# Attention and expert block on one core: the opening merged into the generated order, contexts and block ends as two streams, one bank for the expert products of two tiles

### Which function is being tuned?

```python
mod = (_silu(L0_c) @ L0_wmod).reshape(L0_c.shape[0], 6, 1, -1)
sa, ca, ga, sb, cb, gb = (mod[:, 0], ..., mod[:, 5])
ga = (2 * (ga >= 0) - 1) * jnp.maximum(jnp.abs(ga), 0.25)      # gb alike
h = _layernorm(x) * (1 + ca) + sa
# attention: q, k, v = h @ W.T in 8 heads; softmax(mask(q k^T / 4)) v, causal
x = x + ga * _L0_attn_ref(h, Wq, Wk, Wv)
h = _layernorm(x) * (1 + cb) + sb
# experts: p = softmax(h gate_W^T); cnt of (p > 0.3) one-hot; scale = cnt * p
#          out = (sum_e scale_e * (h expert_W_e^T)) out_W^T
x = x + gb * _L0_ffn_ref(h, gate_W, expert_W, out_W)
```

### What does the change do?

The lead keeps only the loads. Its other steps become three streams that the string merges: L (statistics, weights, modulation, first two norms), K (constants made by GpSimd), W (the three warm stretches; the letter W stands only in the last characters of the new string). The stream E is split into C (contexts) and F (block ends). The expert products of a two-tile block take one PSUM bank and not two. Needs and waits are added for what the lead's order had guaranteed, three constants of the cost estimate differ, and the string is another.

```diff
@@ -76,7 +76,7 @@
 
 WARM_NS = 420
 DRAIN = 97
-LOAD = {"rows": 95, "full": 95, "columns": 25}
+LOAD = {"rows": 95, "full": 50, "columns": 35}
 FILL_TO_TAKE = 220
 TAKE_TO_FILL = {"act": 175, "vec": 145}
 ROWS_TO_SCORES = 1500
@@ -252,7 +252,7 @@
         w = GROUPS[s[1]][1] * P
         return [(s[2] // 2, 2 * (w / 2.4 + 15))], [("act", w * 0.833 + 38 + 106 * s[3])], 200
     if kind == "warm":
-        return [(None, WARM_NS * s[1])], [], 0
+        return [(None, WARM_NS * WARM[s[1]])], [], 0
 
     if kind in ("context", "context_t", "context_add", "max_t"):
         share = BLOCKS[s[1] // 2][1] / TG
@@ -286,7 +286,7 @@
         "context_add": (0, [("vec", 335) if kind == "context_add" and by_vec_add(s[1]) else ("pool", 620)], 100),
         "max_t": (0, [("vec", 130 / share), ("sp", 2400 / share)], ROWS_TO_SCORES),
         "context": (0, [("act", 465)], 200),
-        "context_t": (440, [("vec", 730)], 200), "logits": (900, [("vec", 340)], 300),
+        "context_t": (440, [("vec", 730)], 200), "logits": (300, [("vec", 340)], 300),
         "gate_shift": (0, [("act", 120)], 200), "gate": (0, [("vec", 110)], 100),
         "ffn": (1750, [("vec", 2150)], 200)}[kind]
     return [(None, pe * share)] if pe else [], [(engine, ns * share) for engine, ns in takers], passes
@@ -296,20 +296,21 @@
 
     batches = item_batches()
     maxima = [maxima_units(n) for n in range(NI)]
-    lead = [("loaded", g) for g in range(NG)] + [("warm", WARM[0]), ("spread_zeros",), ("half_rows", 0)]
-    lead += token_stats("stats", 0) + [("silu",)] + token_stats("stats", 1) + [("weights",), ("spread_rows",)]
-    lead += [("half_rows", 1), ("normalize", 0), ("modulation",), ("warm", WARM[1]), ("norm_t", 0), ("normalize", 1)]
-    lead += [("warm", WARM[2]), ("project", 0, 1), ("project", 0, 0), ("norm_t", 1)] + spreads(0)[:4]
-    ends = []
-    for n in range(NI):
-        ends += [("context", n), ("context_t", n), ("context_add", n)] + (finish(n // 2) if n % 2 else [])
+    lead = [("loaded", g) for g in range(NG)]
+    begin = [("tile_stats", "stats", 0), ("mean_var", "stats", 0), ("silu",), ("tile_stats", "stats", 1),
+             ("mean_var", "stats", 1), ("stats", 0), ("weights",), ("stats", 1), ("normalize", 0), ("modulation",),
+             ("norm_t", 0), ("normalize", 1), ("norm_t", 1)]
+    contexts = [(name, n) for n in range(NI) for name in ("context", "context_t", "context_add")]
     return lead, dict(
-        E=ends, X=[(name, n) for n in range(NI) for name in ("max_reduce", "max_high", "max_sum", "max_t")],
-        A=[("project", 1, 1), ("project", 1, 0)] + low_spreads(1)
+        L=begin, W=[("warm", k) for k in range(len(WARM))],
+        K=[("spread_zeros",), ("half_rows", 0), ("spread_rows",), ("half_rows", 1), ("value_zeros",)],
+        C=contexts, F=[s for k in range(NB) for s in finish(k)],
+        X=[(name, n) for n in range(NI) for name in ("max_reduce", "max_high", "max_sum", "max_t")],
+        A=[("project", 0, 1), ("project", 0, 0)] + low_spreads(0) + [("project", 1, 1), ("project", 1, 0)] + low_spreads(1)
         + [s for g in range(SPLIT_GROUPS, NG) for s in prepare(g)[1:4] + low_spreads(g)],
         B=[s for g in range(NG) for s in high_spreads(g)],
         T=[s for g in range(SPLIT_GROUPS, NG) for s in token_stats("stats", g) + [("normalize", g)]],
-        V=[("value_zeros",), ("gates",), ("scale_weights",), ("gated_weights",)] + [("values", g) for g in range(NG)] + [("expert_out",)],
+        V=[("gates",), ("scale_weights",), ("gated_weights",)] + [("values", g) for g in range(NG)] + [("expert_out",)],
         M=[m for n in range(NI) for m in maxima[n]],
         P=[("probs_v", k) for k in range(len(item_passes()))],
         S=[("scores", b, e) for b, (n, _) in enumerate(batches) for e in range(score_slots(n))])
@@ -323,7 +324,9 @@
     last_batch = {n: b for b, (n, _) in enumerate(batches)}
     needs = {("silu",): [("loaded", 0)], ("weights",): [("loaded", 1)], ("modulation",): [("silu",)], ("gates",): [("silu",)], ("scale_weights",): [("gates",)],
              ("gated_weights",): [("scale_weights",)], ("expert_out",): [("gated_weights",)],
-             ("norm2_t", 0): [("gated_weights",)]}
+             ("norm2_t", 0): [("gated_weights",)], ("half_rows", 0): [("spread_zeros",)],
+             ("spread_rows",): [("half_rows", 0)], ("half_rows", 1): [("spread_rows",)], ("value_zeros",): [("half_rows", 1)],
+             ("norm_t", 0): [("modulation",)]}
     for n in range(NI):
         if n % 2:
             needs[("ffn", n // 2)] = [("expert_out",)]
@@ -341,6 +344,7 @@
                 tile = BLOCKS[n // 2][0] + m[2]
                 needs[m] += [("spread", group_of(tile), pair, 0)]
                 needs[m] += [("spread", g, pair, 1) for g in groups_between(TG * m[4], min(TG * m[4] + TG - 1, tile))]
+            needs[m] += [("half_rows", 1)]
             needs[m] += [("max_reduce", n - 2)] if n >= 2 else []
     for chain in [[("context_add", 2 * k + 1)] + finish(k) for k in range(NB)] + [
             token_stats("stats", g) + prepare(g)[:2] for g in range(NG)]:
@@ -348,11 +352,11 @@
             needs[s] = needs.get(s, []) + [t]
     for g in range(NG):
         needs[("tile_stats", "stats", g)] = [("loaded", g)]
-        needs[("values", g)] = [("norm_t", g), ("gated_weights",)]
+        needs[("values", g)] = [("norm_t", g), ("gated_weights",), ("value_zeros",)]
         for qk in range(2):
-            needs[projection(g, qk)] = [("norm_t", g)] + ([("spread", g - 2, p, qk) for p in range(PAIRS)] if g >= 2 else [])
+            needs[projection(g, qk)] = [("norm_t", g), ("weights",)] + ([("spread", g - 2, p, qk) for p in range(PAIRS)] if g >= 2 else [])
             for p in range(PAIRS):
-                needs[("spread", g, p, qk)] = [projection(g, qk)]
+                needs[("spread", g, p, qk)] = [projection(g, qk), ("spread_rows",)]
     for b, (n, j) in enumerate(batches):
         for e in range(score_slots(n)):
             former = slots[b][1]
@@ -368,21 +372,21 @@
 def bank_count(s):
 
     if s[0] in PAIR_STAGES:
-        return 2
+        return BLOCKS[s[1]][1] // 2
     return 1 if s[0] in ACT_STAGES or s[0] in VEC_STAGES else 0
 
 
 ORDER = (
-    "VTTBTTTTVAABMMBMAAATMABMMBMBMMAMMMVMMXAABXMBXMXMVMMMMBAVVMMTAAMABMMSSMXMTSASXMXMMMMATSSASMMMSMSPSMMM"
-    "XSABMVMMABAMMMBATTMMPSMSMMMSSAPSMMMSSAPMSBMEXMXMMSSSMASMMSMABXMPXSMMSSMEPMSBMSABMMMPSSASEMMMSABMMPSM"
-    "EMSSMVMSEESSMSMESPMSBSSSMPXSSEMMSXSSSMMVSMMBSMMXPEMESMSSSXPMSMMVEMSSMSMEMSSEMMSPSEMMEMSSPESMSMMSSMEM"
-    "SPXMESMSSSPSSEMMMMEESSSSPXSMSMPSSSMMXMPPMSXMSMSPSMMSMMPSMSSMMPMSSMMSEPEEMSMSSMPMSMSSESSMMESPEXPMSSES"
-    "SMPPMSMSSMXPMSSSMSPMESXMSPXMSMSPMSSMMMESEMMSMSPMSMSMSPEMSMSSMSSSMPMSMEESMSEEPMMEXXSSESSXPEPMSMMMSPEE"
-    "PMSMMPPPPPMMMSSSPPMSMXSMSPMSSMMSSPEMMMMSSSPPMSSSMMPPMSMSEMSSMSMPPEXMSSSSMEPMESSMXMSESPPMEMSSESMSXPPX"
-    "MSMESMSPMSMMSSPEMSMSMSPMSMSSSEMSMSMSEEPMSEMXSMSPPMSSSSEMEPEPEMSMXSMSPEEMSMMPPXPXPMMSMMSSPPSMMMSMSPPM"
-    "SMSMSPPMSMSSSSPXXESSMMESSMPPXXPMESSMMSSPEMMSSEESMMPEPMSESSSMPEPMSMSMSPPMSMSEMMMSSSEPEPSESXEXESSSSESE"
-    "PPEEXPMMESSSXPPPEMSMSMESPPMSMSMSPPMSMSMSPMSMSMSPPMSMSMSPPEMSMSMSSEXSSSSSPEPPSSSSXSXSPXPSEPPEEEESSSSE"
-    "ESSSSESESPEEPEPEEESSSSPPSSSSSSPPPPPPPPEEEEEEEEEEEEEEEEEEE")
+    "LLKKLLLLLLLLTVLLAALKKTTTBATTVAAAAABMBMMKAAMAABBMBMMMBMBAMMMTMVXAATTXMXMXMMMMVVVAMMMBMMAAAMSSMBBMMMAM"
+    "XMMMXSSSTASSSXMMMSAXMSSMBMMMTSSPTSSAMMMMBBAAMMMPSSMMSSSSMMMXMAXSMAXSSSMPPXSSMMMSSSSMMCMMMSAAMMMMSSSP"
+    "SSMMMBCCMMMSSPPPMCSSMBMAAMMAMABCSSSSMMXMSSXSSSSSMMXPMMMCSSSSPXMBSMMMBMSPPMMSMSSFPSSSMMMPMMMMBSSPMMMS"
+    "SSPCFFFSMMMSSVSMSSCMMMSSSPSSXMSSSSMMMXVCSMMMXSSFMSSXMPFSMMMSSFFFPPMSSSMMPFMFMMFSSSSPMMMMSSSPMMMSSSPC"
+    "MMMSMSPPSSSMMMPMSVMMSSSMPPXMMMSSSSXFXPPMMMXMSSSPPSMMMMSSSCSSMSMMPPMMMSFMSSSPPSSSMPMMMMCFSSSPPCSSMFMS"
+    "SMPXPPMMMFSSSPPMFSMSMSXPPMSMSSSCCFXMMMSXPMMMSSSSPPFMMMMSSSPPFMSSSMMFPSSSSMMPMMMFXXSSXSSFFFXPPCSSSSMM"
+    "MPPPMSMSSMPSSSMMMPFSSSMMMPMMMSSSPPMSMSMSPPMSMSSSMMMMPPPPCCCMSSSSMSMMPCMMMMFSFSSSXSPPFXXXFPPSSMMMFSSP"
+    "MMMMSSSPPFMSSSSMMPMMSSSMSPFMMMSSSSPCPFXXXMMMMSSXSPPCMMSSSMPPSSSMMCSFFFSSMSMMFFFPPPMSMSMSPPMMMSCMSFPP"
+    "MSSSMSPPXPCMSSMMSSPPMMSSSSMPPSSSFFFXMXMXMPSMMSSSPPMSSSSMMPFFCMMSSSPFMSFMXSSSSCSPPPCXXXFFSSSSSSSPFFFF"
+    "FPPCCFFFSFSSSSSSPPPPSSSSSPPPCFSSSSSPFFFPPFPSSFSSSSSFFFPPFPPPPCCCCWCFFWFFFFFFFFFFFFW")
 
 
 def plan():
@@ -653,7 +657,7 @@
                     pool.tensor_scalar(var_eps[:, k, 0:tiles], mean_var[:, k, 0:tiles, 1], EPS, None,
                                        ALU.add).then_inc(eps_added, 1)
                     pool.wait_ge(const_ready, CONSTS["half_neg"])
-                    pool.wait_ge(eps_added, var_no[step] + 1)
+                    pool.wait_ge(eps_added, rstd_no[step] + 1)
                     pool.tensor_tensor(rstd[:, k, 0:tiles], var_eps[:, k, 0:tiles], half_neg[:, 0:tiles],
                                        ALU.pow).then_inc(rstd_ready, 1)
                 elif step[0] in ("normalize", "normalize2") and not by_vec_norm(step):
```

(8 more changed lines are left out.)

### What did one profiled run look like?

One profiled execution on the slowest core, in us unless ns is written; L12 is line 12 of the kernel. 1 busy time (PEld: TensorE's weight loads), 2 busy tenths in 40 slices (PEclk: granted clock), 3 DMA queues, 4 the chain that ended last, 5 costly groups with the idle time before them and its releaser, 6 DMA issues.

```text
span 240.3 us, 7232 instructions
## 1 busy us (share of the span) xinstructions
PE 229.6 (96%) x2752; PEld 141.0 (59%) x2752; DVE 210.3 (88%) x536; ACT 184.1 (77%) x395; POOL 80.0 (33%) x134
## 2 busy tenths in 40 slices
PE   7999999999999999999999999999999999999923
PEld 3486647646566445465765666676666666666511
DVE  3599999999999999999999999999999979943144
ACT  3475877886999857789985589998578987899810
POOL 7997759371463120037020003420020420252010
PEclk9999999999999999999999999999999999999985
DMA  5400000000000001000000100000100000000000
GB/s 156 151 5 0 5 1 5 1 3 3 3 0 8 3 0 46 1 3 0 5 4 0 46 1 3 5 0 3 27 0 4 0 4 26 3 1 3 26 1 22
DMA packets 6818, 3.48 MB, mean 14 GB/s; under 512 B 1656, under 2 KB 6656, under 8 KB 6784
## 3 DMA queue, kind: packets, MB, share of 16 engines
q1 hardware_dynamic: 6208, 2.56, 3.8%
q10 hardware_dynamic: 576, 0.46, 0.6%
HBM read 1.84 MB, written 1.05 MB: 12 GB/s over the span
## 4 chain that ended last, share of the span: by engine, by line
PE 80%; DVE 16%; ACT 2%; issue 1%; POOLq 0%; POOL 0%; DVEq 0%
PE ctx_ps L1103 27%; PE ps L1063 18%; PE ps L1078 18%; DVE part_max L853 12%; PE ps L1123 3%; PE ps L1193 3%; PE ps L1179 2%; PE ctx_ps L1111 2%; PE ps L1164 2%; PE ps L1086 2%; PE ps L1157 2%; ACT probs L759 1%; PE ps L1173 1%; PE ps L1186 1%; DVE max_piece L941 1%
## 5 line engine op out<-in xcount | busy, mean ns | idle before, releaser
L853 DVE TENSOR_REDUCE part_max<-ps 128x1 f32<-128x512 f32 (+3 forms) x288 | 170.0, 650 | 1.8 <-PE ps L1078 0.8
L759 ACT ACTIVATE probs<-ps 128x512 f32<-128x512 f32 x208 | 104.3, 607 | 16.9 <-PE ps L1063 15.9
L1078 PE MATMUL ps<-k_stack,q_stack 48*128 48x512 f32 (+6 forms) x320 | 93.5, 415 | 0.1
L1063 PE MATMUL ps<-q_stack,k_stack 64*128 64x256 f32 (+3 forms) x512 | 89.2, 322 | 0.1
L1103 PE MATMUL ctx_ps<-probs,v_aug 128*32 128x256 f32 (+3 forms) x1024 | 75.0, 399 | 0.1
L1063 PEld LDWEIGHTS ps<-q_stack,k_stack 64*128 64x128 f32 x512 | 60.5, 185 | 18.3 <-DVE part_max L853 6.2
L1078 PEld LDWEIGHTS ps<-k_stack,q_stack 48*128 48x128 f32 (+1 forms) x320 | 49.4, 185 | 25.9 <-DVE part_max L853 10.8
L729 POOL TENSOR_SCALAR_AFFINE_SELECT probs<-probs 128x512 f32<-128x512 f32 x32 | 20.3, 640 | 106.4 <-ACT probs L759 76.8
L756 ACT ACTIVATE probs<-ps 128x512 f32<-128x512 f32 (+3 forms) x96 | 41.8, 498 | 11.4 <-PE ps L1063 11.0
L1103 PEld LDWEIGHTS ctx_ps<-probs,v_aug 128*32 128x32 f32 x1024 | 25.2, 109 | 20.7 <-issue 5.5
L1086 PE MATMUL ps<-mask_half,ident_half 64*128 64x64 bf16 x256 | 25.2, 195 | 0.0
(11 more groups left out here) (93 smaller groups left out, 150.6 us busy)
## 6 DMA issues: line engine op xcount, KB each, us to landing
x_sb<-in_L_attn_hidden_states SPq DMA_DIRECT2D x3, 256.0 KB, 6.1
out_x<-result SPq DMA_DIRECT2D x2, 256.0 KB, 2.4
q_stack<-max_row SPq DMA_DIRECT2D x32, 2.0 KB
out_x<-result SPq DMA_DIRECT2D x4, 128.0 KB, 1.8
x_sb<-in_L_attn_hidden_states SPq DMA_DIRECT2D x2, 128.0 KB, 3.1
wmod<-in_L_wmod ACTq DMA_DIRECT2D x1, 256.0 KB, 4.5
q_stack<-max_row SPq DMA_DIRECT2D x16, 4.0 KB
wmod<-in_L_wmod ACTq DMA_DIRECT2D x1, 128.0 KB, 3.1
```

What stands on the lines that cost most here:

```text
L759: drained(act.activation(probs[:, :, prob_columns(b)].rearrange("p (n e) q -> p e n q", e=2)[:, e], bank.rearrange("p (n q) -> p n q", n=2 ...
L853: dve.tensor_reduce(part_max[:, n % 2, i, heads[0]:heads[-1] + 1:2, c], banks[:, 0, 0:len(heads) * width].rearrange("p (e k) -> p e k", k= ...
L1063: last = pe.matmul(out_at, k_stack[at:at + TILE, p, j * P:(j + 1) * P], q_stack[at:at + TILE, p // 2, tile + q0 // P:tile + tiles, p % 2, ...
L1078: last = pe.matmul(banks[:, 0, m * width:(m + 1) * width], q_stack[at:at + max_rows, p // 2, tile, p % 2, :], k_stack[at:at + max_rows, p, ...
```

### How fast was the old version?

| | |
|---|---|
| median of three runs | 242.7 us (242.21 to 242.86) |
| profiled execution, span | 240.3 us |
| PE / DVE / ACT / POOL busy | 229.6 / 210.3 / 184.1 / 80.0 us |
| VectorE row maxima (L853) | 170.0 us, x288 |
| TensorE maxima, scores, probs times values (L1078, L1063, L1103) | 93.5, 89.2, 75.0 us |
| chain that ended last | PE 80%, DVE 16%, ACT 2% |
| matmuls on zeros (L1111) | 8 in 3.60 us from 1.24 us, 1 at 6.14, 2 in 0.85 us from 7.02 us |
| 210 to 220 us | PE 9.82, DVE 3.89, ACT 10.00 us busy |
| last probs times values ends | 228.05 us |

### Faster or slower?

The kernel now needs 0.84% more time.

The changed kernel is slower: ratio to the kernel before 1.0084, 95% interval 1.0054 to 1.0113, about +2.0 us on 242.2 us. Executions fall into two groups (before 12 of 241.6 to 242.9 and 10 of 246.7 to 249.4 us; after 13 of 242.7 to 245.4 and 9 of 249.2 to 252.1 us); ratios here compare the lower ones, but the traced execution of the changed kernel took 249.18 us, so its trace shows more loss than the 2.0 us.

The account below looks back on a forecast made before the run. TensorE, without a gap through the middle, was taken as the bound, its time counting nearly in full: 242.7 - 2.9 + 2.3 - 0.3 - 0.5 - 0.2 = 241.1 us, between 238.3 and 245.0 us.

Parts of the forecast that it names:

- The opening's clock: Opening: without matmuls on zeros TensorE's clock rises 3 to 5 us later, costing 2.3 us more.
- The credit of 0.3 us: Opening: 0.3 us less for the two stretches of zeros that stood ahead of the projection.
- The middle: Long middle: 103 returns from column quarters to row work against 132 on TensorE, 2.9 us less.
- the forecast's 0.1 us for each: Middle: cost of one change of shape with the way back, estimated from values products; about 0.1 us for each of 29.
- The forecast's 0.2 us for that bank: The bank freed by the expert products gives perhaps 0.2 us.
- The end: End: zeros run during the last statistics, holding the clock high for last transposes and logits; about 0.5 us less.
- The other side: Changes of shape cost nothing unhidden and the clock stays low until about 17 us: 245 us; slower given 0.31.

### Why was the prediction wrong?

**The main cause.** The forecast was 241.1 us, 0.7% faster; the kernel is 0.84% slower (1.0054 to 1.0113), about +2.0 us. The loss lies in the opening: TensorE comes to the first row maximum 4.6 us late, because the gates step (eight matmuls on the late part of wmod, a weight still being loaded) now stands ahead of the first transposes and because the clock of TensorE stays low without the matmuls on zeros. The first maximum starts at 14.6 us in the kernel before and at 19.2 us in the changed one; with the zeros alone put back it starts at 18.0 us, with that step alone moved behind the first projections at 17.8 us, and with both at 15.3 us. The better middle gives back about 2.5 us (211.0 us from the first maximum to the end of the last probs times values with the zeros put back alone, against 213.5 us in the kernel before) and the end about 0.3 us, which leaves 1.8 us. In the traced execution, with its span 6.9 us longer than before, TensorE was also at 1.2 GHz through the first maxima, which made the same stretch 216.0 us, 5 us more than 211.0 us. With both differences undone, three of ten executions took 239.2 to 240.9 us, 0.9905 (0.9863 to 0.9947) of the time before or 2.3 us less. The other seven took 243.5 to 246.7 us, and in the one of them that was traced the clock fell again from about 13 to 27 us.

**The step that was left out.** The forecast took from the diff that the zeros leave the opening, and missed that the string "...LTVLLAAL..." puts the gates step (V) ahead of the first transposes (the L behind it). TensorE works through its list in order, and the gates step needs the late part of wmod, landed at 8.55 us. Its eight matmuls took 1.86 us at the low clock, and the first projections started at 11.73 us, not at 7.87 us, with no entry for it in the sum. With the zeros in place, moving this step behind the first projections brought the first maximum from 18.0 to 15.3 us. By the ratios it was worth 3.3 us (1.0041 to 0.9905), more than the whole loss of 2.0 us, but only in the three of ten executions behind the second ratio; the middle one of all became 1.5 us longer (243.3 to 244.8 us).

**The opening's clock.** The forecast charged 2.3 us for a rise 3 to 5 us later, less 0.3 us for zeros that stood ahead of the projection. The direction was right; the size was not, nor the assumption under it, that work of any kind would bring the rise a few microseconds later. In the changed kernel's two traces TensorE is busy without a gap from 15 us, yet the clock rises only at 31 to 33 us, some 20 us later than before, in or within a microsecond or so behind four-tile projections. The credit of 0.3 us isn't borne out either: in three traces without zeros in the opening and with the gates step behind the first projections, the first projection started at 7.70, 8.16 and 8.26 us, with the zeros at 7.87 and 7.94 us. What the zeros are worth depends on what else the opening does:
- with the gates step ahead of the first transposes, putting the zeros back gave 1.0 us (1.0084 to 1.0041);
- with the gates step behind the first projections, they were worth 7.7 us (1.0225 against 0.9905, the second ratio from three of ten executions), and 2.9 us between the middle ones of all executions (247.6 and 244.8 us);
- in the kernel before, leaving them out cost 7.9 us (1.0327).

With the clock low, the stretch from the first maximum to the last probs times values took 215.8 to 216.9 us in four traces of the new order, and with it up 211.0 and 211.3 us: some 5 us. The changed kernel's executions of 242.7 to 245.4 us left no trace; that their loss is the late start alone (4.6 - 2.5 - 0.3 = 1.8 us, against 2.0 us measured) fits, but how long their clock was low is open. Why the zeros are worth so little with the gates ahead is shown in part: with them back, the clock was up by 4.7 us and fell again during the wait for wmod (0.51 granted from 8 to 9 us).

The Trainium skill says on the page "TensorE: Matmul & The Clock Gate", section "What's actually happening": "the default state is throttled, and activity releases the throttle". The experiments agree as to the zeros, since leaving them out of the kernel before cost 7.9 us, but in the changed kernel's trace the busy row does not tell the level: it read 5.00 of 5 us in each stretch from 15 to 30 us, all at 1.2 GHz. The page "Trainium Kernel Development and Optimization", section "Performance Expectations", calls matmul busy time a bad measure of how close a kernel is to roofline, since matmuls are pipelined; this trace agrees, with PE at 5.00 of 5 us while VectorE fell from 4.8 to 3.7 us busy from 20 to 25 us.

**The middle.** The forecast said that fewer changes between row halves and column quarters (103 returns to row work for 132) save 2.9 us. From the first maximum to the last probs times values, with the clock up in both, it was 211.0 us against 213.5 us: 2.5 us less. The total is near, but its count was wrong. It took every letter of the streams of contexts and block ends as column work, and most of those steps (copies, statistics, gate arithmetic) give TensorE nothing. Counted by the steps that have matmuls, TensorE returns from column work to row work 79 times instead of 90, and from work of either other kind (columns or the full array) 90 times instead of 99; the matmuls in the two traces, in order of their starts, give the same counts. At the forecast's 0.1 us for each, 9 to 11 fewer are worth about 1 us, so that the sum came near is luck. What saved the rest is open: no run kept the order and changed the shapes alone, and the new dealing of banks and the single bank for the expert products of two tiles are in the 2.5 us as well. The forecast's 0.2 us for that bank was not tried by itself.

**The end.** Forecast 0.5 us from a clock kept up by the zeros; the clock was kept up (1.00 granted from 241 to 242 us), and the last transposes and logits took 0.51 and 0.35 us instead of 0.67 and 0.43 us, 0.24 us together. The mechanism was right in this trace; the term was sized as if both lines fell by nearly half, and they fell by a quarter and a fifth. In a second trace of the changed kernel the clock fell before the logits, they took 0.43 us again, and the end was 12.5 us long, against 12.25 us before and 11.96 us in the first trace: the gain isn't certain.

**The other side.** The forecast named as the strongest way to a slower kernel, at 245 us, a clock that stays low until about 17 us together with changes of shape that save nothing. Half of that came about: the traced clock stayed low, and for longer (to 31 us and beyond), while the middle did gain. The wait ahead of the first transposes stood in neither case. A late first maximum counts nearly in full, because VectorE, busy 39.4 of 40 us in the middle, can't make it up.

### What carries over to other kernels?

When a reordered list changes the opening, walk it engine by engine against the landing times of the loads before costing anything: on an engine that works in order, one step with a late input ahead of the critical ones holds up all that stands behind it; here the first projection started 3.9 us later, and moving the step away brought the first maximum forward by 1.4 to 2.7 us. Matmuls that compute nothing are to be judged by the level at which the work behind them runs: durations of the same projection at several places tell the level even where the clock column reads 1.00. And undo the opening's parts together as well as singly; here one of them alone made the kernel 3.4 us slower, and both made it 4.3 us faster in three executions of ten. Look at all execution times and not at the shortest alone: in the other seven most of the gain was gone.

### What did the runs show of the hardware that was not expected?

- TensorE stayed at the low level through 15 us without a gap in its busy row (15 to 30 us of the changed kernel, 5.00 of 5 us in each stretch), mostly on row maxima and spreads by halves of the rows. It rose within the matmuls on zeros, where they stood right before the first maxima, or in or shortly behind the four-tile projections.
- It can fall while the busy row shows no gap: with the zeros back and the gates step moved, the eight gate matmuls at 9.63 us took 1.05 us (1.86 us at the low level), and from 13 to 20 us the granted clock was 0.50, with PE busy 7.00 of 7 us. The last gap ahead of the fall was 0.38 us long and ended at 11.06 us.
- With the zeros back and the gates step ahead, it was up at 4.7 us and down from about 8 us, after TensorE had worked 0.56 of 3 us while it waited for wmod.
- The durations of the same 16 projections (1.94 us at a granted 0.50, 1.07 us at 1.00) tell the level where the clock column still reads 1.00.
